# The router as the stationary operand of the logits' products, in a kernel with a gated recurrence and a mixture of experts

## The edit

The router's two parts now stand in the middle of a tile of zeros, 112 columns for each K part, and this tile is the stationary operand. For sequence c a window of 64 columns is taken so that its 16 router columns come to rows 16c to 16c + 15 of the result; the other rows get zero added. The high and the low part of `hT` move through it, 512 columns at a time: four products for a sequence, all of them adding into one sum of 64 rows by 512 tokens in the same PSUM bank. ScalarE copies this sum once to SBUF, TensorE turns it back by four transposes between two groups of gate products, and VectorE reads the turned logits in another order. The low part of the tokens now meets the router's low part as well. GpSimd zeroes the new tile before the constants are ready.

```diff
--- before.py
+++ after.py
@@ -102,7 +102,10 @@
         restart = put("restart", [P, S])
         Wr = put("Wr", [P, K, E])
 
-        Wr_two = put("Wr_two", [P, K, 2, E], F32R)
+
+        HE = 2 * E
+        Wr_wide = put("Wr_wide", [P, K, (2 * B - 1) * HE], F32R)
+        Wr_at = (B - 1) * HE
         stats, mv = put("stats", [P, T, 6]), put("mv", [P, T, 2])
         tv, rn1, nb1, negm = put("tv", [P, T]), put("rn1", [P, T]), put("nb1", [P, T]), put("negm", [P, T])
         q, q2, qt = put("q", [P, T]), put("q2", [P, T]), put("qt", [P, T])
@@ -159,6 +162,7 @@
         moe_at = room(20 * KB - 256)
         at_lane = put("at_lane", [P, TOP * T, P], F16, moe_at)
         zero = put("zero", [P, ROW], F32, moe_at)
+        logit_rows = put("logit_rows", [B * HE, S], F32, moe_at + 4 * KB)
         id_block = put("id_block", [P, TOP * T, NB + 1], F16, moe_at + 8 * KB)
         h2_first = put("h2_first", [P, J, D], F32, moe_at + 8 * KB + 2560)
         junk_first = put("junk_first", [P, J, D], BF16, moe_at + 8 * KB + 2560)
@@ -217,7 +221,8 @@
         xh_ready, xh_half = [sem(f"xh_ready{b}") for b in range(B)], sem("xh_half")
         xh_stored = [sem(f"xh_stored{b}") for b in range(B)]
         xT_done, hT_hi, hT_split, wr_hi, wr_split = sem("xT_done"), sem("hT_hi"), sem("hT_split"), sem("wr_hi"), sem("wr_split")
-        logit_done, logit_copied = sem("logit_done"), sem("logit_copied")
+        logit_done, logit_rows_ready, logit_turned, logit_copied = (sem("logit_done"), sem("logit_rows_ready"),
+                                                                    sem("logit_turned"), sem("logit_copied"))
         tables_ready, q_ready = sem("tables_ready"), sem("q_ready")
         zero_row, zero_stored = sem("zero_row"), sem("zero_stored")
         x_copied = sem("x_copied")
@@ -419,15 +424,20 @@
                 pe.wait_ge(hT_split, K * (c + 1))
                 if c == 0:
                     pe.wait_ge(wr_split, 1)
+                at = Wr_at - c * HE
+                for h in range(2):
+                    for k in range(K):
+                        last = product(ps[0:B * HE, LOGIT, :], Wr_wide[:, k, at:at + B * HE], hT[c][h][:, k, :],
+                                       c + h + k == 0, c == B - 1 and h + k == 2, True)
+                last.then_inc(logit_done, 1)
+
+            def turn_logits():
+
+                pe.wait_ge(logit_rows_ready, 1)
                 for j in range(J):
-                    t = J * c + j
-                    for k in range(K):
-                        rows_hi, rows_lo = (hT[c][h][:, k, j * P:(j + 1) * P] for h in range(2))
-                        product(ps[:, LOGIT, t * 2 * E:(t + 1) * 2 * E], rows_hi,
-                                Wr_two[:, k, :, :].rearrange("p h e -> p (h e)"), k == 0, False, True)
-                        last = product(ps[:, LOGIT, t * 2 * E:t * 2 * E + E], rows_lo, Wr_two[:, k, 0, :],
-                                       False, k == K - 1, True)
-                last.then_inc(logit_done, 1)
+                    last = nc.tensor.transpose(ps[:, LOGIT, j * B * HE:(j + 1) * B * HE],
+                                               logit_rows[:, j * P:(j + 1) * P], ident[0:B * HE, 0:B * HE])
+                last.then_inc(logit_turned, 1)
 
             def aiv(b, n):
 
@@ -611,6 +621,7 @@
             aiv(1, 3)
             logits(3)
             aiv(1, 4)
+            turn_logits()
             output_projection(0, 0)
             output_projection(0, 1)
             aiv(1, 5)
@@ -810,7 +821,11 @@
 
             def split_router():
                 act.wait_ge(router_loaded, 16)
-                A.activation(Wr_two[:, :, 0, :], Wr[:, :, :], ACT.Copy).then_inc(wr_hi, 1)
+                A.activation(Wr_wide[:, :, Wr_at:Wr_at + E], Wr[:, :, :], ACT.Copy).then_inc(wr_hi, 1)
+
+            def copy_logits():
+                act.wait_ge(logit_done, B)
+                A.activation(logit_rows[:, :], ps[0:B * HE, LOGIT, :], ACT.Copy).then_inc(logit_rows_ready, 1)
 
             def decay(b, r):
                 act.wait_ge(aiv_done, 6 * b + r + 1)
@@ -949,6 +964,7 @@
             split_h(3)
             decay(1, 0)
             decay(1, 1)
+            copy_logits()
             weights_hi(3)
             input_gate(1, 0)
             input_gate(1, 1)
@@ -1089,8 +1105,8 @@
 
             def split_router():
                 dve.wait_ge(wr_hi, 1)
-                V.tensor_tensor(Wr_two[:, :, 1, :], Wr[:, :, :], Wr_two[:, :, 0, :].bitcast(F32),
-                                ALU.subtract).then_inc(wr_split, 1)
+                V.tensor_tensor(Wr_wide[:, :, Wr_at + E:Wr_at + HE], Wr[:, :, :],
+                                Wr_wide[:, :, Wr_at:Wr_at + E].bitcast(F32), ALU.subtract).then_inc(wr_split, 1)
 
             def gated_value(b, r):
                 dve.wait_ge(ig_ready, K * b + r + 1)
@@ -1135,10 +1151,11 @@
                                            op1=ALU.subtract).then_inc(h2T_split, 1)
 
             def take_logits():
-                dve.wait_ge(logit_done, B)
-                two = ps[:, LOGIT, 0:2 * T * E].rearrange("p (t h e) -> p t h e", h=2, e=E)
-                chain.step(V.tensor_copy(logit[:, :, :], two[:, :, 1, :]))
-                V.tensor_tensor(logit[:, :, :], logit[:, :, :], two[:, :, 0, :], ALU.add).then_inc(logit_copied, 1)
+                dve.wait_ge(logit_turned, 1)
+                two = ps[:, LOGIT, 0:2 * T * E].rearrange("p (j c h e) -> p j c h e", c=B, h=2, e=E)
+                by_row = logit[:, :, :].rearrange("p (c j) e -> p j c e", c=B)
+                chain.step(V.tensor_copy(by_row, two[:, :, :, 1, :]))
+                V.tensor_tensor(by_row, by_row, two[:, :, :, 0, :], ALU.add).then_inc(logit_copied, 1)
 
             def top_two():
                 dve.wait_ge(logit_copied, 1)
@@ -1490,6 +1507,7 @@
             G.memset(minus_half[:, :], -0.5)
             G.memset(ones[:, :], 1.0)
             G.memset(restart[:, :], 0.0)
+            G.memset(Wr_wide[:, :, :].bitcast(F32), 0.0)
             chain.step(G.memset(minus_one[:, :], -1.0))
             G.affine_select(out=before[:, :], in_=before[:, :], compare_op=ALU.is_gt, fill=0.0, base=0,
                             pattern=[[1, P]], channel_multiplier=-1)
```

## The program it belongs to

```python
x = L0_attn_x
xn = _layernorm(x, axis=-1)
x = x + _L0_attn_ref(xn, ...) + _L0_ffn_ref(xn, w_router, w_fc, w_proj)

# in _L0_ffn_ref, x_flat is 2048 x 256, w_router 256 x 8
router_logits = x_flat @ w_router
top_vals, top_idx = jax.lax.top_k(router_logits, TOP_K)   # TOP_K = 2
probs = jax.nn.softmax(top_vals, axis=-1)
```

## Baseline

| | |
|---|---|
| time, median of 3 runs | 288.89 us (288.81 to 288.93) |
| span of the profiled execution | 286.9 us |
| TensorE matmul busy (PE) | 279.4 us, 97% |
| TensorE weight load busy (PEld) | 249.2 us, 87% |
| VectorE busy (DVE) | 202.7 us, 71% |
| ScalarE busy (ACT) | 170.9 us, 60% |
| GpSimd busy (POOL) | 145.8 us, 51% |
| chain that ended last | PE 90%, DVE 5%, POOL 2%, issue 2%, ACT 1% |

### One profiled run, no edit

The page is one execution under the profiler, slowest core; times in us unless marked ns, Lnnn a source line. Parts: engine busy times, 40 slices in busy tenths (PEclk is TensorE's granted clock), DMA queues, the critical chain, the costliest instruction groups (busy, mean ns, idle before and its releaser), DMA issues.

```text
span 286.9 us, 5651 instructions
## 1 busy us (share of the span) xinstructions
PE 279.4 (97%) x1825; PEld 249.2 (87%) x1825; DVE 202.7 (71%) x467; ACT 170.9 (60%) x365; POOL 145.8 (51%) x138
## 2 busy tenths in 40 slices
PE   6999999999999999999999899999999999999995
PEld 5888988888988898898998789989989999888895
DVE  3899899989988978836558686555446545446973
ACT  3797967999759555536675545437477545432331
POOL 5498020433750135864877777666786776620000
PEclk9999999999999999999999999999999999999999
DMA  6999990017995011444244444344344534449922
GB/s 210 344 377 383 386 409 0 0 11 113 243 267 115 0 40 39 76 68 64 56 77 70 75 64 73 62 69 61 61 78 77 84 62 56 55 84 358 331 75 73
DMA packets 32584, 36.92 MB, mean 129 GB/s; under 512 B 4390, under 2 KB 29740, under 8 KB 32524
## 3 DMA queue, kind: packets, MB, share of 16 engines
q0 software_dynamic: 9616, 13.01, 28.2%
q1 hardware_dynamic: 20672, 21.31, 22.4%
q10 hardware_dynamic: 2268, 2.23, 2.2%
HBM read 24.68 MB, written 13.96 MB: 135 GB/s over the span
## 4 chain that ended last, share of the span: by engine, by line
PE 90%; DVE 5%; POOL 2%; issue 2%; ACT 1%; POOLq 0%; ACTq 0%; DVEq 0%
PE ps L396 75%; PE ps L656 6%; PE ps L479 5%; PE ps L400 1%; PE ps L492 1%; PE ps L413 1%; DVE hT_lo L1087 1%; POOL rn L1504 1%; DVE Wpj_lo L1247 1%; DVE stats L1059 0%; DVE X L1080 0%; DVE dec L1118 0%; POOL Waiv_raw L1541 0%; PE ps L507 0%; DVE xgT_lo L1322 0%
## 5 line engine op out<-in xcount | busy, mean ns | idle before, releaser
L1552 POOL DMA_INDIRECT xg<-xh_dram,gather_u x39 | 46.6, 1195 | 47.4 <-DVE picks L1314 34.8
L1561 POOL DMA_INDIRECT acc_dram<-yb,gather_u x39 | 61.9, 1587 | 16.3 <-issue 9.4
L396 PE MATMUL ps<-h2T_lo,Wgu_hi 128*128 128x512 f32 (+1 forms) x132 | 42.9, 386 | 0.0
L396 PE MATMUL ps<-h2T_hi,Wgu_hi 128*128 128x512 f32 (+1 forms) x132 | 40.9, 391 | 0.0
L396 PE MATMUL ps<-h2T_hi,Wgu_lo 128*128 128x512 f32 (+1 forms) x132 | 40.1, 385 | 0.0
L396 PE MATMUL ps<-Wd_hi,guT_hi 128*128 128x256 f32 x128 | 36.3, 284 | 0.1
L1331 DVE TENSOR_TENSOR aT_lo<-ps,aT_hi 128x256 fp32r<-128x256 f32 x39 | 16.6, 425 | 27.9 <-ACT aT_hi L911 21.1
L396 PE MATMUL ps<-Wd_hi,guT_lo 128*128 128x256 f32 x128 | 36.1, 282 | 0.0
L396 PE MATMUL ps<-Wd_lo,guT_hi 128*128 128x256 f32 x128 | 36.1, 282 | 0.0
L1252 DVE TENSOR_TENSOR gu<-gu,ps 128x512 f32<-128x512 f32 x31 | 21.2, 684 | 14.0 <-PE ps L396 10.9
L869 ACT ACTIVATE gu<-ps 128x512 f32<-128x512 f32 x31 | 18.4, 595 | 20.2 <-PE ps L396 20.2
(11 more groups left out here) (190 smaller groups left out, 683.7 us busy)
## 6 DMA issues: line engine op xcount, KB each, us to landing
sums<-acc_dram SPq DMA_DIRECT2D x8, 512.0 KB, 7.8
acc_dram<-zero SPq DMA_DIRECT2D x1, 2176.0 KB, 14.8
Wgu_raw<-in_L_attn_w_gate_up_dram SPq DMA_DIRECT2D x4, 512.0 KB, 9.3
Wfc_raw<-in_L_ffn_w_fc_dram SPq DMA_DIRECT2D x4, 512.0 KB, 13.7
xh_dram<-X ACTq DMA_DIRECT2D x4, 512.0 KB, 7.9
Wpj_raw<-in_L_ffn_w_proj_dram SPq DMA_DIRECT2D x4, 512.0 KB, 9.8
X<-in_L_attn_x_dram SPq DMA_DIRECT2D x3, 512.0 KB, 6.3
out_dram<-X SPq DMA_DIRECT2D x3, 512.0 KB, 4.8
```

The lines of the kernel that those rows point to most:

```text
L396: return nc.tensor.matmul(dst, lhs, rhs, start=start, stop=stop, skip_group_check=group)
L1552: pool.indirect_dma_start(out=xg[i % XG][:, :], out_offset=None, in_=xh_dram, in_offset=bass.IndirectOffsetOnAxis(ap=gather_u[:, i:i + 1], ...
L1561: pool.indirect_dma_start(out=acc_dram[i % 2], in_=yb[i % YB][:, :], in_offset=None, compute_op=ALU.add, out_offset=bass.IndirectOffsetOnA ...
```

## A guess before measuring

TensorE was taken to bound the kernel where the change acts, busy in 97% of the span. Terms: -1.8 us for logits less transposes, +0.15 mask wait, +0.2 memset, sum -1.45 us: 287.45 us, range 286.9 to 288.4.

## On the chip

Change in run time: -0.37%.

The changed kernel took 287.85 us beside 288.85 us for the kernel before, each the median of six runs; the ratio is 0.9963, with a 95% interval of 0.9949 to 0.9976. It is faster by 1.0 us, inside the range of 286.9 to 288.4 us, where 1.45 us less were forecast. Two more sets of runs of the same kernel gave 0.9990 (0.9975 to 1.0005) and 0.9975 (0.9958 to 0.9991), so the gain is small and uneven from set to set: the medians of these two sets are 288.57 and 287.74 us, the first of them above the range. The experiments show where a part of the gain goes; why the sets differ is only partly shown.

A forecast was written before the change was run, and what follows sets the result against it.

The forecast's parts named there:

- The gain ahead of the count: Router logits on TensorE: four wide products replace a sequence's small ones, 0.73 us saved for each of three; transposes take 0.4 back.
- The first sequence gave nothing: First sequence's logits lie where TensorE later waits for VectorE, so their saving was to give nothing.
- 32 small products for a sequence: One sequence's logits on TensorE before: 1.70 us in all, about 0.106 us for each pair of products.
- The two caps: Output projection needs VectorE's scan, at most 1.85 us gained; token count needs VectorE's mask, a wait of about 0.15 us.
- VectorE's mask: At the token count: mask near 37.95 us, TensorE there near 37.85, a wait of about 0.15 us.
- ScalarE's copy: Copy of the logits ahead of the transposes: should be hidden behind 1.45 us of gate products.
- The zeroing on the start's path: GpSimd's new memset of 224 columns at the kernel's start: about 0.2 us, on the path.
- The gain reaches the end nearly whole: After the count, later stages follow TensorE and weight transfers are issued as ScalarE gets on, so nearly all 1.45 us stays.

## Review

### Why the prediction was right, and the step that failed

**The number: right, with luck in it.** Forecast were 287.45 us in a range of 286.9 to 288.4 us, 1.45 us less than before; measured were 287.85 us, 1.0 us less. A second set of 12 runs gave 288.57 us, outside the range, and a third 287.74 us; the median of all 30 runs is 287.9 us. That the first set fell inside is partly luck.

**The gain ahead of the count: right.** The prediction put four 512-column products of 0.24 us in place of a sequence's small ones, 0.73 us less for each of three sequences, and took 0.4 us off for the transposes. Measured were 0.94 us in place of 1.70, and 0.38 us for the transposes. From the turning of the third sequence (the transposes of its inputs) to the count of tokens by expert the kernel took 18.88 us before and 17.27 us after, 1.61 us less; forecast were 1.65. The first sequence gave nothing, as forecast: what its logits save goes into a wait of 0.38 us for ScalarE and a longer one for VectorE (0.35 us, 0.17 before), where only one for VectorE was named. With an addition at the end moved, which is told below, the changed kernel took 287.03 us; with the low-part products of three sequences issued twice on top, which puts six wide products, 1.4 us, back on TensorE, the stretch to the count grew to 18.48 us and the whole kernel took 288.27 us beside 288.38 before: TensorE's time is the cause of the gain.

**What made the small products slow.** The description of the kernel before and the prediction counted 32 small products for a sequence; there are 16, and each took 0.106 us, not each pair. The total of 1.70 us was read from the rows and is right. The views by tile of the kernel before hold 32 and 32 products for four sequences, and its timeline has them 0.11 us apart:

```profile
L396 PE MATMUL ps<-Wr_two,hT_hi x32: 172/256/256, 15.1 to 33.1; 128*128 128x16 f32 x32
...
L396 PE MATMUL ps<-Wr_two,hT_lo x32: 252/252/253, 15.1 to 33.3; 128*128 128x8 f32 x32
```

```profile
31.80 0.26 PE L396 MATMUL ps<-Wr_two,hT_hi 128*128 128x16 f32 x1
31.92 0.25 PE L396 MATMUL ps<-Wr_two,hT_lo 128*128 128x8 f32 x1
32.03 0.26 PE L396 MATMUL ps<-Wr_two,hT_hi 128*128 128x16 f32 x1
...
70.90 0.98 PE L507 MATMUL ps<-id_block,at_lane 128*128 128x40 f16 x32
71.73 0.37 PE L396 MATMUL ps<-Wd_hi,guT_hi 128*128 128x256 f32 x1
```

Columns of 16 and of 8 have the same spacing of 0.11 us, so it isn't the moving columns that cost; each product brings a stationary operand of 128 columns of its own. By the Trainium skill, page "TensorE: Matmul & The Clock Gate", section "LDWEIGHTS (loading the stationary operand)", a load of P columns takes P / 1.2 ns, an estimate of 107 ns for 128, and the spacing in this trace agrees. It isn't a fixed price of every product either: the 32 fp16 products in the rows, each with its own load of 128 columns, take 0.83 us, 0.026 us each. No run changed the load alone, so that it is the load of the fp32r operand which sets the 0.11 us is argued from these spacings and not shown. A wide product has one such load for 512 moving columns and took 0.23 us, and the stationary operand of 64 columns, with 48 of them zeros, is as fast as one of 128.

**The two caps: right.** The prediction held that the output projection can't start before VectorE's scan of the first sequence ends near 32.9 us, and that the transposes just fill the room. (The room, 34.82 less 32.93 us, is 1.89 us, where the prediction has 1.85.) The projection started at 33.10 us with no wait. With the addition at the end moved and the low-part products left out, 1.4 us less of TensorE, it started at 32.89 us after a wait of 0.75 us for the scan; the count then came only 0.29 us earlier in its stage. VectorE's mask held the count for about 0.2 us, 0.15 forecast. ScalarE's copy was hidden behind the gate products, as forecast: it was done at 32.02 us, the transposes began at 32.72.

**The zeroing on the start's path: right in size.** It took 0.22 us, and TensorE's first product moved from 2.83 to 3.05 us. Whether it costs the whole time as much was not shown: with the addition moved, the kernel took 286.89 us with the zeroing off the path and 287.03 us with it on, and the executions differ by more than that in their first 21 us.

**"The gain reaches the end nearly whole": wrong.** This is the failed step. TensorE was ahead by 1.40 us until about 258 us. There, in step 26 of the feed-forward layer's steps 0 to 31, VectorE's list has the first addition of the experts' sums ahead of the split that TensorE needs for its down products. VectorE waited 1.90 us for the load of these sums instead of 1.28, the addition came only 0.78 us earlier than before, and TensorE waited 0.53 us for the split. From step 26's multiplication to the last additions the changed kernel took 23.94 to 24.10 us in three traces, the kernel before 23.35. The prediction named no row of the last 30 us. With that one addition moved behind the split, the changed kernel took 287.03 us beside 288.44 us before (ratio 0.9952), and this stretch 23.18 us. In a further run with this move the load took 7.4 us to its first use, and the stretch 23.84 us: the move hides a load of the usual length, not a longer one. The same move in the kernel before gave about 0.2 us, not clear of noise. So the main cause of the outcome, 1.0 us in the times and 0.8 us in the spans, is 1.6 us less of TensorE ahead of the count, of which the zeroing takes about 0.2 at the start of the trace and the wait behind the sums' load about 0.6 at its end.

**What stays open.** Why the sums came late is shown only in part. The last scatter ahead of their load is issued 7.7 us ahead of step 26's multiplication in every trace. From there to the load's issue by SyncE it took 3.70 us before and 3.88, 3.89 and 3.91 us in the three traces of the changed kernel, and from the load's issue to the first addition 5.95 us before and 6.40, 6.50 and 6.32 us. So 0.2 us come from the scatter and 0.4 to 0.6 us from the load. The load's length doesn't go with TensorE's lead: with the low-part products issued twice, and all but 0.4 us of the lead gone, it was 6.71 us, and with them left out at most 5.75 us. No run shows what sets it.

The times of the changed kernel spread over 286.5 to 289.1 us, those of the kernel before over 288.0 to 289.1. Beside the same 288.44 us, the changed kernel took 288.57 us as it is and 287.03 us with the addition moved, 1.5 us apart, and the traces put 0.8 to 0.9 us of that at the end. One weight transfer of 7.9 us held TensorE for 0.8 us in the execution whose span was 287.4 us; that such transfers account for the rest, and for the other long times, is only supposed.

### What to carry to other kernels

Count the products with a stationary operand of their own, not the multiplications: here a thin fp32r operand of 8 or 16 columns did better on the stationary side, with the wide one moving, even though zeros had to be placed around it and the result had to be turned back (1.61 us less up to the count). When TensorE gets ahead, walk the list of every other engine to the end and look for a wait on a transfer that stands ahead of something TensorE needs; an idle time of that engine that cost little before can take the gain. Here the work behind that wait could stand one place later in the list, at no cost that the runs show.

### What the runs showed that was not expected

The same load of sums by the same instructions took from 5.8 to 7.4 us to its first use, and the first 21 us of the changed kernel differed by 0.6 us between executions (20.61 to 21.22 us at the turning of the third sequence). Eight equal filler products near 5.9 us, whose results nobody uses, took 0.62 us in one of them and 1.03 us in the two others, with a granted clock of 1.00, the 2.4 GHz level, in the rows of each. No run shows what sets these differences.
